# First-layer biases of a routed feed-forward layer: gathered once, loaded to all partitions, added by VectorE

## The diff under test

The table of first-layer biases is now an input of its own, `b1_rows` (128 rows, one for each tree and group, of 136 columns, in f32). Once the groups of the slot tiles are known, an indirect DMA of GpSimd gathers one row for each slot tile, and a DMA stores them as `b1_tiles` in DRAM. For every turn SyncE's queue loads the 408 values of the trio into all 128 partitions. VectorE adds them to the products from PSUM, in place in that buffer, and the masks then read the sum from SBUF. The one-hot products on TensorE, the copies of the one-hot columns on ScalarE and the loads of the bias tables in bf16 parts are gone. TensorE may fill the PSUM place again once the sum is done, where it waited for the whole mask before.

```diff
                     sp.dma_start(rows[b][:, :, :], src[n] if isinstance(n, int) else
                                  src[bass.ds(n, 1), :, :, :].rearrange("a p t d -> p (a t) d")).then_inc(two["rows_in"][b], 16)
+                    sp.wait_ge(two["hid_masked"][b], turn)
+                    sp.dma_start(b1_all[b][:, :], b1_tiles[r:r + 1, bass.ds(n * TRIO * COLS, TRIO * COLS)].broadcast_to(
+                        [P, TRIO * COLS])).then_inc(two["b1_in"][b], 16)
                     if r == QKV:
                         sp.wait_ge(two["base_in"][b], (it + k // 2) * 16)
...
+            def hidden_biases(first, trees):
+                pool.wait_ge(s["b1_at"], 2 if first else 1)
+                for r in range(trees):
+                    pool.indirect_dma_start(b1_got[:, r, :], None, b1_rows, bass.IndirectOffsetOnAxis(
+                        ap=group_at[:, first + r:first + r + 1], axis=0)).then_inc(s["b1_got"], 16)
+
+            def store_biases(first, trees):
+                pool.wait_ge(s["b1_got"], 16 * (first + trees))
+                for r in range(trees):
+                    pool.dma_start(b1_tiles[first + r, :].rearrange("(t c) -> t c", c=COLS), b1_got[0:SLOT_TILES, r, :]).then_inc(
+                        s["b1_stored"], 16)
...
+                dve.wait_ge(two["b1_in"][b], 16 * (turn + 1))
+                both = b1_all[b][:, :].rearrange("p (t c) -> p t c", c=COLS)
+                V.tensor_tensor(both, h, both, ALU.add).then_inc(two["hid_summed"][b], 1)
+                dve.wait_ge(two["hid_summed"][b], turn + 1)
+                h = both
                 V.tensor_scalar(low[:, :, :, 0], h[:, :, HID:HID + LOWN], 0.0, None, ALU.is_le)
...
-                A.copy(hot[b][:, :], group_hot[r // QKV][:, bass.ds((r % QKV) * P + (it * 2 + k) * TRIO, TRIO)])
                 A.copy(rowsT[b], bank(b, TRIO * P)).then_inc(two["rowsT"][b], 1)
...
                 pe.wait_ge(two["rowsT"][b], turn + 1)
-                pe.wait_ge(two["hid_masked"][b], turn)
+                pe.wait_ge(two["hid_summed"][b], turn)
                 for t, g in enumerate(groups):
                     to = bank(2 + b)[:, t * COLS:(t + 1) * COLS]
-                    T.matmul(to, hot[b][:, t:t + 1].broadcast_to([PARTS * GROUPS, P]), b1_v, start=True, stop=False)
-                    last = T.matmul(to, rowsT[b][:, t * P:(t + 1) * P], w1_v[:, bass.ds(g * COLS, COLS)], start=False, stop=True)
+                    last = T.matmul(to, rowsT[b][:, t * P:(t + 1) * P], w1_v[:, bass.ds(g * COLS, COLS)], start=True, stop=True)
```

More of the change, by code:

```diff
@@ L50 @@
 B2_LEN = LPG * GROUPS * D
-BIAS_LEN = B2_LEN + GROUPS * COLS
+BIAS_LEN = B2_LEN
 TREES = 4
@@ L67, with build @@
 assert all((h * FEAT) // P == h and ((h + 1) * FEAT - 1) // P == h + 1 for h in range(PACK))
-def build(nc, x, w1, w2, bias, wroot, nbroot, wqkv, gamma, wout, out):
+def build(nc, x, w1, w2, bias, b1_rows, wroot, nbroot, wqkv, gamma, wout, out):
     def sb(name, shape, dt=FP32):
@@ L81, in build @@
     slots_f = nc.dram_tensor("slots_f", (SLOTS, 2 * D + 1), FP32, kind="Internal").ap()
+    b1_tiles = nc.dram_tensor("b1_tiles", (TREES, SLOT_TILES * COLS), FP32, kind="Internal").ap()
     bias_parts = nc.dram_tensor("bias_parts", (PARTS, TREES * BIAS_LEN), BF16, kind="Internal").ap()
@@ L127, in build @@
     group_colc = sb("group_colc", [P, QKV])
-    group_hot = [sb("group_hot", [PARTS * GROUPS, QKV * P], BF16), sb("group_hot_f", [PARTS * GROUPS, P], BF16)]
-    group_id = sb("group_id", [PARTS * GROUPS, 1])
-    hot = [sb(f"hot_{b}", [PARTS * GROUPS, TRIO], BF16) for b in range(2)]
+    group_at = sb("group_at", [P, TREES], I32)
+    b1_all = [sb(f"b1_all_{b}", [P, TRIO * COLS]) for b in range(2)]
+    b1_got = b1_all[0][:, :].rearrange("p (r c) -> p r c", c=COLS)
     group_row = [sb("group_row", [1, QKV, TRIOS, GPT], I32), sb("group_row_f", [1, 1, TRIOS, GPT], I32)]
@@ L135, in build @@
     moments = picked[:, :, :].rearrange("p t w -> p (t w)")[:, 0:TILES * 6].rearrange("p (t m) -> p t m", m=6)
-    W_COLS = GROUPS * (COLS + D) + (GROUPS * D + COLS) // 2
+    W_COLS = GROUPS * (COLS + D) + GROUPS * D // 2
     KEPT_COLS = TPB * HEADS * VCOLS + 2 * HFEAT + 2 * SPANS * P + FEAT
@@ L149, in weights @@
         b2_v = a[0:TRIO * PARTS * LPG, at:at + GROUPS * D // 2].bitcast(BF16)
-        at += GROUPS * D // 2
-        b1_v = a[0:PARTS * GROUPS, at:at + COLS // 2].bitcast(BF16)
-        return w1_v, w2_v, b2_v, b1_v
+        return w1_v, w2_v, b2_v
     cut_at = [0]
@@ L232, in build @@
     s = {n: sem(n) for n in (
-        "root_in", "attn_w_in", "bias_in", "bias_split", "bias_stored", "zeroed", "consts", "pool_step",
+        "root_in", "attn_w_in", "bias_in", "bias_stored", "zeroed", "consts", "pool_step",
         "moments", "var_ready", "sd_ready", "vx_ready", "sdx_ready", "sdxe_ready", "sdr_ready",
@@ L243, in build @@
         "a_ykeep", "a_ytr", "a_yT",
-        "a_logit", "a_bits", "a_z", "zeroed_f", "unused_ready", "ones_again")}
+        "a_logit", "a_bits", "a_z", "zeroed_f", "unused_ready", "ones_again", "b1_at", "b1_got", "b1_stored")}
     two = {n: [sem(f"{n}_{b}") for b in range(2)] for n in (
         "x_in", "r_staged", "r_tr", "r_xT", "r_logit", "r_bits", "rank", "picked", "rank_f", "picked_f",
-        "rows_in", "rows_tr", "rowsT", "hid_ready", "hid_masked", "hid_tr", "hidT", "leafT", "res_ready",
+        "rows_in", "b1_in", "hid_summed", "rows_tr", "rowsT", "hid_ready", "hid_masked", "hid_tr", "hidT", "leafT", "res_ready",
         "res_out", "stored", "q_staged", "k_in", "v_in", "base_in", "summed", "out_done")}
@@ L275, in load_biases @@
     def load_biases(eng, r):
-        _, _, b2_v, b1_v = weights(r)
+        _, _, b2_v = weights(r)
         at = r * BIAS_LEN
@@ L281, in load_biases @@
                               bias_parts[n, at:at + B2_LEN].rearrange("(j f) -> j f", j=LPG)).then_inc(b_in[r], 16)
-        for n in range(PARTS):
-            eng.dma_start(b1_v[n * GROUPS:(n + 1) * GROUPS, :],
-                          bias_parts[n, at + B2_LEN:at + BIAS_LEN].rearrange("(g c) -> g c", g=GROUPS)).then_inc(b_in[r], 16)
     def link(eng, signal, count):
@@ L353, in load_rows @@
                 sp.wait_ge(scattered[r], 16 * TILES)
+                sp.wait_ge(s["b1_stored"], 16 * (QKV if r < QKV else TREES))
                 def load(it, k):
@@ L386, in _ @@
             sp.wait_ge(s["a_ykeep"], BATCH)
-            w1_v, w2_v, _, _ = weights(QKV)
+            w1_v, w2_v, _ = weights(QKV)
             sp.dma_start(w1_v, w1[QKV], max_dma_last_dim=8192).then_inc(w_in[QKV], 16)
@@ L415, in _ @@
             step(nc.gpsimd.memset(same_tree[:, :], 1.0))
-            for n in range(PARTS):
-                step(nc.gpsimd.iota(group_id[n * GROUPS:(n + 1) * GROUPS, :], pattern=[[0, 1]], base=0, channel_multiplier=1,
-                                    allow_small_or_imprecise_dtypes=True))
             nc.gpsimd.memset(same_tree[:, :].rearrange("p (r g) -> p r g", r=QKV)[:, :, 0:1], 0.0).then_inc(s["consts"], 1)
@@ L450, in _ @@
             pool.wait_ge(s["zeroed"], 16 * (1 + (QKV - 1) * BATCH // 2))
+            def hidden_biases(first, trees):
[8 more added lines that the diff above has]
+                        s["b1_stored"], 16)
+            hidden_biases(0, QKV)
             for r in range(QKV):
+                if r == 1:
+                    store_biases(0, QKV)
                 for t in range(TILES):
@@ L462, in load_weights @@
             def load_weights(r):
-                w1_v, w2_v, _, _ = weights(r)
+                w1_v, w2_v, _ = weights(r)
                 load_biases(pool, r)
@@ L509, in _ @@
             pool.wait_ge(s["zeroed_f"], 16 * PIECES_F)
+            hidden_biases(QKV, 1)
             for t in range(TILES):
+                if t == TILES // 2:
+                    store_biases(QKV, 1)
                 if t % TPB == 0:
@@ L644, in place @@
                 dve.wait_ge(s["grow_ready" + f], 1)
+                for r in range(trees):
+                    to = QKV if f else r
+                    last = V.tensor_scalar_add(group_at[:, to:to + 1], group_colc[:, r:r + 1], float(to * GROUPS))
+                last.then_inc(s["b1_at"], 1)
                 V.tensor_copy(group_row[1 if f else 0][:, :, :, 0:TRIO],
                               bank(5, trees * P)[0:1, :].rearrange("p (r j) -> p r j", r=trees)[:, :, 0:SLOT_TILES].rearrange(
-                                  "p r (n t) -> p r n t", t=TRIO))
-                V.tensor_scalar(group_hot[1 if f else 0][:, :], bank(5, trees * P)[0:PARTS * GROUPS, :], group_id[:, :], None,
-                                ALU.is_equal).then_inc(s["group_ready" + f], 1)
+                                  "p r (n t) -> p r n t", t=TRIO)).then_inc(
+                                      s["group_ready" + f], 1)
             def slots_of(step, trees, oh, where, f, it, b):
@@ L903, in _ @@
                     A.copy(stageT[b][:, :], bank(b)).then_inc(two["r_xT"][b], 1)
-            w1_v, w2_v, _, _ = weights(0)
```

(23 more changed lines are left out.)

## The computation

```python
def _fff(x, nw, nb, w1, b1, w2, b2, act):     # DEPTH = 8: 255 nodes, 256 leaves
    node = jnp.zeros(x.shape[:2], dtype=jnp.int32)
    for _ in range(DEPTH):
        logit = jnp.einsum('bsd,bsd->bs', x, nw[node]) + nb[node]
        node = 2 * node + 1 + (logit > 0).astype(jnp.int32)
    leaf = node - NN
    h = act(jnp.einsum('bsd,bsdl->bsl', x, w1[leaf]) + b1[leaf])
    return jnp.einsum('bsl,bsld->bsd', h, w2[leaf]) + b2[leaf]

q, k, v = _fff(xn, q...), _fff(xn, k...), _fff(xn, v...)      # relu
y = xn + softmax(q k^T / sqrt(128)) v
ffn = y + _fff(y, f...)                                       # gelu
```

## Baseline

| | before |
|---|---|
| median of 3 runs | 737.22 us (734.47 to 739.44) |
| the profiled execution | 737.45 us, span 735.8 us |
| TensorE matmul busy | 566.6 us (77%) |
| TensorE weight load busy | 458.6 us (62%) |
| VectorE busy | 426.2 us (58%) |
| GpSimd busy | 373.4 us (51%) |
| ScalarE busy | 261.0 us (35%) |
| DMA | 103.07 MB, mean 140 GB/s |

### One profiled run, no edit

One profiled execution on the slowest core, in us unless ns is written; L12 is line 12 of the kernel. 1 busy time (PEld: TensorE's weight loads), 2 busy tenths in 40 slices (PEclk: granted clock), 3 DMA queues, 4 the chain that ended last, 5 costly groups with the idle time before them and its releaser, 6 DMA issues.

```text
span 735.8 us, 16151 instructions
## 1 busy us (share of the span) xinstructions
PE 566.6 (77%) x4430; PEld 458.6 (62%) x4431; DVE 426.2 (58%) x1285; ACT 261.0 (35%) x657; POOL 373.4 (51%) x455
## 2 busy tenths in 40 slices
PE   0056769999997779997999998899996672588870
PEld 0055256666766568896889887677784441477760
DVE  5756696777774336664566665366776631266650
ACT  0011235655563124443444444354442130222210
POOL 5623487777770430018771200577651677077773
PEclk9985579999999989999999999799998775699985
DMA  7998915544540484459765543212200632554410
GB/s 225 337 284 269 282 47 141 125 120 124 154 99 1 70 307 131 134 138 299 224 179 143 150 128 115 86 53 80 71 18 1 242 136 106 138 149 130 133 33 0
DMA packets 126765, 103.07 MB, mean 140 GB/s; under 512 B 10213, under 2 KB 115842, under 8 KB 125936
## 3 DMA queue, kind: packets, MB, share of 16 engines
q10 hardware_dynamic: 58480, 37.39, 18.1%
q1 hardware_dynamic: 54608, 35.00, 16.8%
q0 software_dynamic: 13648, 30.32, 13.2%
HBM read 49.82 MB, written 48.58 MB: 134 GB/s over the span
## 4 chain that ended last, share of the span: by engine, by line
PE 47%; DVE 15%; issue 11%; DMA 10%; POOL 8%; ACT 4%; ACTq 1%; DVEq 1%; SPq 0%; POOLq 0%
PE psum L1333 8%; PE psum L1366 7%; POOL out L522 5%; DVE arena L310 4%; DMA rows<-slots 4%; PE psum L1222 4%; POOL slots_f L515 3%; PE psum L1315 3%; DMA stage<-token_rows 3%; PE psum L1415 3%; PE psum L1348 3%; PE psum L1231 2%; PE psum L1332 2%; PE psum L1205 2%; DVE path L601 2%
## 5 line engine op out<-in xcount | busy, mean ns | idle before, releaser
L455 POOL DMA_INDIRECT slots<-token_rows,dest x96 | 106.0, 1105 | 36.9 <-issue 29.0
L1333 PE MATMUL psum<-arena,leaf_place 128*128 x504 | 116.6, 316 | 0.4
L1366 PE MATMUL psum<-arena,leaf_place 128*128 x504 | 116.8, 316 | 0.0
L459 POOL DMA_INDIRECT sort_then_gather<-sorted_out,dest x64 | 60.5, 945 | 84.4 <-DMA sorted_out<-leaf_place 54.5
L1315 PE MATMUL psum<-eye,rows 128*128 128x128 f32 x252 | 70.3, 285 | 31.4 <-DMA rows<-slots_f 19.9
L1366 PEld LDWEIGHTS psum<-arena,leaf_place 128*128 128x128 f32 x504 | 80.0, 200 | 4.7
L1333 PEld LDWEIGHTS psum<-arena,leaf_place 128*128 128x128 f32 x504 | 79.8, 198 | 4.8
L522 POOL DMA_INDIRECT out<-leaf_place,arena x63 | 61.9, 983 | 36.1 <-DVE leaf_place L762 18.1
L310 DVE TENSOR_TENSOR arena<-arena 128x480 f32<-128x480 f32 (+14 forms) x210 | 72.4, 423 | 11.1 <-ACT arena L940 10.8
L742 DVE TENSOR_SCALAR low<-psum 128x21 bf16<-128x21 f32 x84 | 15.5, 185 | 96.3 <-PE psum L1333 96.1
L1348 PE MATMUL psum<-eye,leaf_place 128*128 128x128 f32 x252 | 70.2, 282 | 0.0
(11 more groups left out here) (200 smaller groups left out, 1234.9 us busy)
## 6 DMA issues: line engine op xcount, KB each, us to landing
rows<-slots SPq DMA_DIRECT2D x63, 192.0 KB
sorted_out<-leaf_place ACTq DMA_DIRECT2D x63, 192.0 KB
slots_f<-unused_row ACTq DMA_DIRECT2D x6, 1349.2 KB, 9.8
slots<-unused_row ACTq DMA_DIRECT2D x8, 1008.0 KB
arena<-in_w POOLq DMA_DIRECT2D x16, 272.0 KB, 5.7
arena<-in_w POOLq DMA_DIRECT2D x16, 256.0 KB, 5.7
arena<-slots_f SPq DMA_DIRECT2D x21, 193.5 KB
slots<-unused_row ACTq DMA_DIRECT2D x1, 4032.0 KB
```

The source lines that it names most:

```text
L455: pool.indirect_dma_start(slots[r], bass.IndirectOffsetOnAxis(ap=dest[:, t, r:r + 1], axis=0), xn_all[:, t, :], None).then_inc(scattered[r ...
L459: pool.indirect_dma_start(to, None, sorted_out[r], bass.IndirectOffsetOnAxis(ap=at[:, tile, r % QKV:r % QKV + 1], axis=0)).then_inc(done, 16)
L1333: last = T.matmul(to, rowsT[b][:, t * P:(t + 1) * P], w1_v[:, bass.ds(g * COLS, COLS)], start=False, stop=True)
L1366: last = T.matmul(to, hidT[b][:, t * P:(t + 1) * P], w2_v[:, bass.ds(g * D, D)], start=False, stop=True)
```

## Forecast, written ahead of the run

It took a two-turn loop through SyncE's queue as the bound: 6.9 us, or 3.55 a turn with the added bytes, against 3.19. That made 23 us over 63 turns, plus 1 us in the last stage: 761 us, range 728 to 785.

## On the chip

The kernel now needs 10.3% more time.

The changed kernel takes 812.63 us (median of 4 runs, 810.99 to 812.91), against 735.97 us (734.47 to 739.44) for the kernel before in the same comparison: ratio 1.103, 95% interval 1.098 to 1.108. It is 77 us slower. The profiled execution took 812.91 us, with a span of 811.3 us.

The account below looks back on a forecast made before the run.

Parts of the forecast that it names:

- a loop over two turns: Three trees' leaf stages: mask, bias-load issue, rows' landing and rest of the turn take 6.9 us for two turns.
- the term of 2.82 us for the landing of the rows: In the two-turn loop of the leaf stages: rows take 2.82 us from issue to the first transpose.
- mask with sum: In the two-turn loop: VectorE's mask, 1.85 us before, becomes 2.45 us long with the added sum.
- queue and issues: In the two-turn loop: semaphores 0.3 us and issue of the bias load 0.42 us on SyncE's queue.
- rest of the turn: In the two-turn loop: the turn's remaining products and transposes until the hidden sums are ready, 0.9 us.
- the allowance that it then made for the added bytes: Three trees' leaf stages: 208 KB more a turn on the queues raise the turn from 3.45 to 3.55 us.
- 23 were forecast: Three trees' leaf stages: 0.36 us more a turn than 3.19 us, over 63 turns, costs 23 us.
- The prediction's rival, 720 us: Leaf stages: rows landing in under 1.9 us leave TensorE's turn at 2.9 us; faster by over 1% given 0.16.
- The last leaf stage was forecast at 1 us: Last leaf stage: GpSimd's scatters set 3.86 us a turn, the loop stays below; 0, and 1 us for its start.
- at most 19 us: TensorE in the three trees: three weight loads fewer save 0.3 us a turn, at most 19 us over 63 turns.

## Afterwards

### Why the prediction was wrong

The prediction said slower, for the reason that the runs confirmed, and its time of 761 us (728 to 785) was 52 us too low.

**The direction and the cause were right: the queue's order.** The prediction was that the rows of turn n+1, issued behind a bias load that waits for the mask of turn n-2, would close a loop over two turns. In the changed kernel's trace one round of this loop took 7.81 us, where two turns took 6.37 us before. With nothing moved but the order, rows ahead of the bias load, the kernel took 761.5 instead of 812.63 us; with only the wait and a 32-byte load added to the old kernel it took 774.08 instead of 736 us (of these 38 us up to 12, an estimate, are the small load's own issue of 0.70 us). This is the main cause of the outcome: rows that were prefetched early enough came to be issued after VectorE's mask, and TensorE's transposes waited 58.4 us for the three trees' rows, where they had waited 10.7 us. The Trainium skill says in "DMA: Bandwidth & Descriptors", in the section on the anatomy of one DMA, that DMA engines do not wait on semaphores and that the wait is taken by the issuing sequencer before dispatch. The trace agrees: the bias load is issued at 423.40 us, 0.2 us after the end of the mask that it waits for, and the rows behind it at 423.94 us.

**The step that failed: the term of 2.82 us for the landing of the rows.** It was read at the start of the last leaf stage, where the queues were nearly idle. With a 204 KB bias load just ahead, rows took 3.85 us from issue to landing in the round from 421 to 429 us, 3.9 in the median. The other terms were near: mask with sum 2.1 (2.45 said), queue and issues 0.7 (0.72 with the semaphores), rest of the turn 1.07 (0.9). Together they give 7.8 instead of the 6.9 that the prediction had, and the allowance that it then made for the added bytes, up to 7.1 us for two turns, had no row behind it and was far too small. The three trees took 66 us longer, where 23 were forecast: 1.05 us a turn and not 0.36.

**What the sum left out besides.** The round of 7.81 us is 3.9 us a turn, but over the third tree a turn took 4.13 us (3.10 before). One of the longer turns, 4.60 us with no wait for rows, ran with TensorE at a granted clock of 0.51, its level of 1.2 GHz, after TensorE had waited 1.27 us for rows and been busy 3.03 of 4.30 us. The granted clock was 0.85, 0.85 and 0.92 in the three trees, against 0.93, 0.95 and 1.00 before; had TensorE been busy throughout, that would be some 25 of the 66 us, an estimate and an upper bound from these shares and the lengths of the stretches. It came with the late rows: with only the order moved back the third tree ran at 1.00 again. The prediction also took one turn for all three trees. In the first two, loads of the next tree's weights held rows for up to 10.08 us before the change and 13.96 us after it.

**Why the landing is so long was not foreseen.** The prediction counted bytes. With 128 different source rows in place of one row read 128 times, same bytes and same pieces, the kernel took 792.31 us, 20 us less, and rows landed in 3.4 instead of 3.8 us. With 8 of the 408 columns it took 783.74 us. Between 275 and 340 us the rows on the chain that ended last landed in 3.9 us in the changed kernel, 3.3 with different rows, 3.1 with 8 columns in 128 pieces, and 2.6 in the old kernel with the wait and one piece of 32 bytes. So the term of 2.82 was about right for a queue without bias loads, and the bias load made the rest. Its single row is shown by a run that changed nothing else; how its bytes and its many pieces share what is left is not.

The prediction's rival, 720 us, asked for rows that land in under 1.9 us; by the prediction's own terms it would be 1.7 (two turns of 2.9 less the other 4.07). The shortest landing in the changed kernel was 2.4 us, so it didn't arise.

**The last leaf stage was forecast at 1 us and cost 14.5.** The prediction held that GpSimd's scatters set its turn, with room for the new loop. But their start came later, the scatters and their landing took longer, and VectorE came late for some of them. VectorE may not refill a result buffer before its scatters have landed. In the chain of the changed kernel (start, us, what):

```profile
717.36 0.98 POOL out L537
...
718.65 4.23 DMA out<-leaf_place,arena
...
723.13 0.57 DVE leaf_place L785
```

The landing is 4.23 us here, where the chain of the kernel before has 3.06 us, and GpSimd stood idle for 1.25 us behind the scatter of 718.65 us, where before its scatters followed each other at 1.3 us.

GpSimd's waits for VectorE in this stage rose from 18.1 us in 4 places (the longest, the start, 17.1) to 30.2 us in 10 (the longest 23.9), and its scatters from 61.9 to 64.9 us. That is 6.8 us at the start, 5.3 in later waits and 3.0 in longer scatters, together near the 14.5. With the order moved and 8 columns loaded the stage took 107.8 us, 1.1 above the 106.7 before: so this loss, too, lay in the queue's order and the transfers. The two parts come apart: with the order alone moved the longest wait, the start, fell from 23.9 to 17.5 us, but the landings on that chain stayed at 4.0 to 4.6 us and the stage took 115.0 us; with the 8 columns alone the landings fell to about 3.0 us, but the start stayed at 21.7 us and the stage took 113.6 us.

**The gain on TensorE was real for its own work and nothing for the kernel.** The prediction allowed at most 19 us if nothing else intervened. With the order moved and next to no bias traffic the kernel was still 1.4% slower than before (747.74 us, interval of the ratio 1.008 to 1.019). In its third tree TensorE's busy share fell from 96% to 91%, while a turn took 3.16 us on average, no less than the 3.13 before. VectorE's sum of 0.58 us lies in the same round. That it eats the gain is argued from the trace; no run took the sum away alone. It doesn't explain the 11 us still lost: the third tree took 62.6 us against 62.0, and 8 us of the loss lie in the first two trees, where the next tree's weights are loaded; why they lose there stays open.

### What to carry to other kernels

Before putting a load with a wait into a queue, look at what stands behind it: the wait delays every later prefetch of that queue. Put the loads that TensorE needs first ahead of the one that waits, or on another queue, and work out the loop: wait, issues, landing, use. Take the landing from a stretch with the traffic that there will be, not from a quiet one; a step of one microsecond in a loop over two turns is half a microsecond in each of 63. Look at the stretches apart: turns beside large loads of another queue are not the turns between them.

### What the runs showed of the hardware

- Beside a load that sent one DRAM row of 1632 bytes to 128 partitions other transfers landed later than beside 204 KB from 128 different rows: rows in 3.8 against 3.4 us, results in 4.0 against 3.1 us, with the same order and waits. The loads themselves landed in 3.6 us (one row, in the kernel with the order moved) and 2.7 us (different rows, order not moved). Why one row is slower to read stays open.
- The small loads were not free. With 32 bytes for each of 128 partitions from one row, and the order moved, the kernel was only 5 us faster than with 204 KB from different rows, a difference about as large as its uncertainty. The issue of one piece of 32 bytes took 0.70 us of SyncE's queue, that of 204 KB in 128 pieces 0.33 us.
- TensorE's granted clock fell with its waiting. In the third tree it was 1.00 while TensorE was busy 59.91 of 63 us, and 0.92 in the changed kernel, whose late rows left it busy 64.90 of 83 us, with the lower level of 1.2 GHz from 429.7 to 433.2 us (0.51 granted). A transpose of rows took 0.42 us at that level and 0.27 us at 2.4 GHz.
